# Sheaf layer of a graph kernel: 20 of 125 columns summed by one-hot matmuls, gathers and scatter-adds in turn

## What was changed

Twenty columns of each chunk (105 to 124, `MT`) are no longer scatter-added. Their values go to `VP`. One chunk later VectorE makes the one-hots of the low and high part of their source numbers (`onehots`, `src_bits`), ScalarE multiplies the high one-hot by each of the 16 values (`tiles_act`, 16 copies a column) and TensorE adds four products a column to four banks of PSUM that stay over all chunks (`tiles_pe`). At the end the sums go to an eleventh accumulator, `acc_pe`. To make room in PSUM, `row_ps` and `hidden` share buffers, `column_sum` shares that of the transposes, and `vectors_ps` is single. To make room in SBUF, `VAL` lies in `V` and `Y` in `XY`.

Second, GpSimd's order: for k of 2 and more it first waits for `sum_rows` of k-2, and then six gathers of chunk k stand in front of each five scatter-adds of k-2, 21 times.

```diff
+MT = 20
@@ tile_buffers
+        o.OL = sb("low_onehot", [P, MT, P])
+        o.OH = sb("high_onehot", [P, MT, NT], BF16)
+        o.MV = [sb(f"placed_values{b}", [P, D, NT]) for b in range(2)]
+        o.VP = [sb(f"matmul_values{b}", [P, MT, D]) for b in range(2)]
+        o.acc = self.ps("node_sums", [P, 4, 512], c)
@@
+    def onehots(self, v, w, o, k, b):
+
+        if not first(k, 1):
+            v.wait_ge(o.s_tile, k * MT)
+        for i in range(MT):
+            v.tensor_scalar(o.OL[:, i, :], self.iota_f[:], o.LO[b][:, i:i + 1], None, ALU.is_equal)
+            ins = v.tensor_scalar(o.OH[:, i, :], self.iota_f[:, 0:NT], o.HI[b][:, i:i + 1], None, ALU.is_equal)
+        w(ins)
+        v.sem_inc(o.s_oh, 1)
+
+    def tiles_act(self, a, o, k, b):
+
+        a.wait_ge(o.s_oh, k + 1)
+        for i in range(MT):
+            if not (first(k, 1) and i < 2):
+                a.wait_ge(o.s_tile, k * MT + (i - 1))
+            r = (b * MT + i) % 2
+            for d in range(D):
+                last = self.nc.scalar.activation(o.MV[r][:, d, :], o.OH[:, i, :], ACT.Copy, scale=o.VP[b][:, i, d:d + 1])
+            last.then_inc(o.s_mv, 1)
+
+    def tiles_pe(self, pe, o, k, b):
+
+        pe.wait_ge(o.s_oh, k + 1)
+        for i in range(MT):
+            r = (b * MT + i) % 2
+            pe.wait_ge(o.s_mv, k * MT + (i + 1))
+            for m in range(4):
+                last = pe.matmul(o.acc[:, m, 0:4 * NT], o.OL[:, i, :], o.MV[r][:, 4 * m:4 * m + 4, :].rearrange("p d h -> p (d h)"),
+                                 start=first(k, 1) and i == 0, stop=False, skip_group_check=True)
+            last.then_inc(o.s_tile, 1)
@@ scatter_pool
         g.wait_ge(o.s_ixs, k + 1)
+        g.sem_inc(o.s_pass, 1)
         rounds = o.cols // PER_SET
...
             s = (b * rounds + q) % SETS
-
+            if beside is not None:
+                beside(q)
             g.wait_ge(o.s_sv, k * o.sums + -(-(q + 1) * PER_SET // 4))
@@ sheaf_edges, gpsimd
-                        for j in range(CH):
-                            g.indirect_dma_start(G[b][:, j, :], None, self.tab17, bass.IndirectOffsetOnAxis(
-                                ap=IX[b][:, j:j + 1], axis=0)).then_inc(s_g[b], 16)
-                        if not first(k, 2):
-                            self.scatter_pool(g, o, k - 2, b)
+
+                        def rows(a, n):
+                            for j in range(a, min(a + n, CH)):
+                                g.indirect_dma_start(G[b][:, j, :], None, self.tab17, bass.IndirectOffsetOnAxis(
+                                    ap=IX[b][:, j:j + 1], axis=0)).then_inc(s_g[b], 16)
+                        if first(k, 2):
+                            rows(0, CH)
+                        else:
+                            n = -(-CH * PER_SET // o.cols)
+                            self.scatter_pool(g, o, k - 2, b, beside=lambda q: rows(q * n, n))
@@ sheaf_edges, tensor
+                        if not first(k, 1):
+                            self.tiles_pe(pe, o, k - 1, 1 - b)
                         self.scatter_pe(pe, o, k)
@@ sheaf_edges, scalar
+                        if not first(k, 1):
+                            self.tiles_act(a, o, k - 1, 1 - b)
                         self.scatter_act(a, o, k, b)
@@ sheaf_edges, vector
                         v.sem_inc(s_used, 1)
+                        if not first(k, 1):
+                            self.onehots(v, w, o, k - 1, 1 - b)
+                        self.src_bits(v, w, o, srcc[:, SC:CH], b)
                         for q in range(SG):
...
-                        w(v.tensor_tensor(o.VAL[:], Q[:, :, 0:D], bcast(DD[b][:].unsqueeze(2), [P, CH, D]), ALU.mult))
+                        w(v.tensor_tensor(o.VP[b][:], Q[:, SC:CH, 0:D], bcast(DD[b][:, SC:CH].unsqueeze(2), [P, MT, D]), ALU.mult))
+                        w(v.tensor_tensor(o.VAL, Q[:, 0:SC, 0:D], bcast(DD[b][:, 0:SC].unsqueeze(2), [P, SC, D]), ALU.mult))
```

More of the change, by code:

```diff
@@ L958, in scatter_buffers @@
         o.cols, o.sums = cols, -(-cols // 4)
-        o.VAL = sb("edge_values", [P, CH, D])
+        if not find_first:
+            o.VAL = sb("edge_values", [P, CH, D])
         o.SV = [sb(f"column_sums{b}", [P, cols, D]) for b in range(2)]
@@ L967, in scatter_buffers @@
             o.DT = sb("row_change", [P, CH])
-        if find_first:
-            o.row_ps = [self.ps(f"src_row{b}", [P, 512], c) for b in range(2)]
-            o.sum_ps = self.ps("column_sum", [P, 2, 256], c)
         o.s_val, o.s_row, o.s_eq, o.s_sum, o.s_sv, o.s_ixs, o.s_chunk, o.s_pass = (sem(x) for x in (
@@ L975, in scatter_buffers, with tile_buffers @@
         return o
+    def tile_buffers(self, c, o):
+        sb, sem = (lambda n, s, d=F32: self.sb(n, s, d, c)), (lambda n: self.sem(n, c))
+        o.LOI = sb("src_bits", [P, MT], I32)
+        o.LO = [sb(f"src_low{b}", [P, MT]) for b in range(2)]
+        o.HI = [sb(f"src_high{b}", [P, MT]) for b in range(2)]
+        o.OL = sb("low_onehot", [P, MT, P])
[3 more added lines that the diff above has]
+        o.acc = self.ps("node_sums", [P, 4, 512], c)
+        o.s_oh, o.s_mv, o.s_tile, o.s_out, o.s_kept = (sem(x) for x in (
+            "onehots_ready", "values_placed", "tile_summed", "node_sums_copied", "node_sums_out"))
     def src_bits(self, v, w, o, src, b):
@@ L1017, in scatter_pe @@
                 pe.wait_ge(o.s_val, k + 1)
-            if not first(k, 1) or q >= 1:
-                pe.wait_ge(o.s_sv, k * o.groups + q)
-            for j in range(n):
-                last = pe.matmul(o.sum_ps[:, q % 2, j * D:(j + 1) * D], o.EQ[q % 2][:, j, :], o.VAL[:, 4 * q + j, :],
-                                 start=True, stop=True)
-            last.then_inc(o.s_sum, 1)
+            if q < o.sums:
+                if not first(k, 1) or q >= 1:
+                    pe.wait_ge(o.s_sv, k * o.sums + q)
+                for j in range(n):
+                    last = pe.matmul(o.sum_ps[:, q % 2, j * D:(j + 1) * D], o.EQ[q % 2][:, j, :], o.VAL[:, 4 * q + j, :],
+                                     start=True, stop=True)
+                last.then_inc(o.s_sum, 1)
             if q + 2 < o.groups:
@@ L1055, in scatter_act, with scatter_pool @@
             a.wait_ge(o.s_chunk, k - 1)
-        for q in range(o.groups):
-            n = min(4, CH - 4 * q)
-            a.wait_ge(o.s_sum, k * o.groups + (q + 1))
+        for q in range(o.sums):
+            n = min(4, o.cols - 4 * q)
+            a.wait_ge(o.s_sum, k * o.sums + (q + 1))
             self.nc.scalar.activation(o.SV[b][:, 4 * q:4 * q + n, :], o.sum_ps[:, q % 2, 0:n * D].rearrange("p (a b) -> p a b", b=D),
                                       ACT.Copy).then_inc(o.s_sv, 1)
-    def scatter_pool(self, g, o, k, b):
+    def scatter_pool(self, g, o, k, b, beside=None):
         g.wait_ge(o.s_ixs, k + 1)
+        g.sem_inc(o.s_pass, 1)
         rounds = o.cols // PER_SET
@@ L1225, in sheaf_edges @@
             D0 = sb("first_dst_rows", [P, W])
-            o = self.scatter_buffers(c, True, CH)
+            SC = CH - MT
+            o = self.scatter_buffers(c, True, SC)
+            self.tile_buffers(c, o)
             srcc = sb("src_chunk", [P, CH])
             o.SRC = srcc
-            tp = self.ps("xyT_ps", [P, 512], c)
-            pre = [self.ps(f"hidden_ps{b}", [P, 512], c) for b in range(2)]
-            vp = [self.ps(f"vectors_ps{b}", [P, 512], c) for b in range(2)]
+            o.VAL = V[:].rearrange("p c f -> p (c f)")[:, 0:SC * D].rearrange("p (c f) -> p c f", f=D)
+            tp = self.ps("xyT_sums_ps", [P, 512], c)
+            pre = [self.ps(f"hidden_row_ps{b}", [P, 512], c) for b in range(2)]
+            vp = self.ps("vectors_ps", [P, 512], c)
+            o.row_ps = pre
+            o.sum_ps = tp[:].rearrange("p (a b) -> p a b", a=2)
             s_ix = [sem(f"index_in{b}") for b in range(2)]
@@ L1284, in products @@
                             pe.wait_ge(s_xt, k * SG + (q + 1))
-                            if not first(k, 1) or q >= 2:
-                                pe.wait_ge(s_vc, k * SG + (q - 1))
+                            if not first(k, 1) or q >= 1:
+                                pe.wait_ge(s_vc, k * SG + q)
                             def second(j):
@@ L1290, in second @@
                                 for i in range(4):
-                                    last = pe.matmul(vp[q % 2][:, (4 * i + j) * 32:(4 * i + j + 1) * 32], R[j % 2][:, i * P:(i + 1) * P],
+                                    last = pe.matmul(vp[:, (4 * i + j) * 32:(4 * i + j + 1) * 32], R[j % 2][:, i * P:(i + 1) * P],
                                                      W2b[:], start=True, stop=True)
```

31 lines of the change are left out of this document (19 added, 12 removed).

## The computation

```python
xs, xd = (x[src], x[dst])
def reflection(a, b):
    h = jax.nn.relu(jnp.concatenate([a, b], axis=1) @ W1.T + b1)
    return h @ W2.T + b2
def householder(v):
    vn = v / jnp.maximum(jnp.linalg.norm(v, axis=1, keepdims=True), 1e-12)
    return jnp.eye(d)[None] - 2.0 * vn[:, :, None] * vn[:, None, :]
F_s = householder(reflection(xs, xd))
F_d = householder(reflection(xd, xs))
L_sd = -jnp.einsum('eki,ekj->eij', F_s, F_d)
```

## The kernel as it stood

| | us |
|---|---|
| median of 3 runs | 30667.15 (30660.14 to 30674.6) |
| the profiled execution's time | 30666.43 |
| its span, first to last instruction | 30664.7 |
| GpSimd (POOL) busy | 22984.6 |
| VectorE (DVE) busy | 9883.1 |
| TensorE (PE) busy | 9394.4 |
| ScalarE (ACT) busy | 1834.7 |

### Its profile

The page is one execution under the profiler, slowest core; times in us unless marked ns, Lnnn a source line. Parts: engine busy times, 40 slices in busy tenths (PEclk is TensorE's granted clock), DMA queues, the critical chain, the costliest instruction groups (busy, mean ns, idle before and its releaser), DMA issues. The chain is left out here.

```text
span 30664.7 us, 179472 instructions
## 1 busy us (share of the span) xinstructions
PE 9394.4 (31%) x51963; PEld 7918.7 (26%) x51963; DVE 9883.1 (32%) x15504; ACT 1834.7 (6%) x4735; POOL 22984.6 (75%) x19698
## 2 busy tenths in 40 slices
PE   0000001000001644444434344337766765200004
PEld 0000001000001533344333344336655654100003
DVE  1444442111112433333233333223433432333331
ACT  0000000000000100000000000001111111000000
POOL 5777775777776888888888888868888884577775
PEclk9999997555555555555555555567877876555556
DMA  2111110111111111111111111222222221566664
GB/s 74 33 28 33 33 28 20 29 29 29 26 28 14 14 8 11 11 11 11 11 11 9 11 11 11 8 35 14 12 14 14 13 10 32 170 205 205 205 205 133
DMA packets 2263178, 1387.68 MB, mean 45 GB/s; under 512 B 1145037, under 2 KB 2108962, under 8 KB 2245106
## 3 DMA queue, kind: packets, MB, share of 16 engines
q0 software_dynamic: 1331008, 603.76, 16.9%
q10 hardware_dynamic: 814800, 576.02, 6.0%
q1 hardware_dynamic: 116450, 196.97, 1.9%
HBM read 667.39 MB, written 707.96 MB: 45 GB/s over the span
## 5 line engine op out<-in xcount | busy, mean ns | idle before, releaser
L1080 POOL DMA_INDIRECT acc<-column_sums,sum_rows x5875 | 9754.5, 1660 | 1823.7 <-issue 1774.4
L669 POOL DMA_INDIRECT gathered<-gat_table,src_index x6250 | 6046.1, 967 | 2052.6 <-issue 2052.6
L1893 POOL DMA_INDIRECT gathered<-message_table,src_index x3125 | 3050.1, 976 | 987.9 <-issue 952.1
L1265 POOL DMA_INDIRECT gathered<-sheaf_table,src_index x3125 | 3003.0, 961 | 1026.0 <-issue 1025.0
L1021 PE MATMUL column_sum<-edge_values,equal_src 128*128 128x16 f32 x6250 | 1363.6, 358 | 4868.9 <-ACT column_sums L1059 3426.3
L1021 PEld LDWEIGHTS column_sum<-edge_values,equal_src 128*128 128x128 f32 x6250 | 1424.7, 332 | 4883.2 <-issue 3434.4
L517 PE MATMUL transposed<-ident,last_rows 128*128 128x128 f32 (+3 forms) x5 | 2.2, 441 | 8608.7 <-DVE sums L549 8608.7
L517 PEld LDWEIGHTS transposed<-ident,last_rows 128*128 128x128 f32 (+3 forms) x5 | 0.7, 148 | 8610.3 <-DVE sums L549 8610.3
L1034 DVE TENSOR_TENSOR equal_src<-src_row,src_chunk 128x512 f32<-128x512 f32 (+1 forms) x800 | 543.2, 679 | 4333.3 <-PE src_row L1005 4320.0
L717 DVE TENSOR_TENSOR scores<-alpha_dst,gathered 128x375 f32<-128x375 f32 (+1 forms) x50 | 34.8, 696 | 5625.1 <-DMA gathered<-gat_table,src_index 5625.1
L1005 PE MATMUL src_row<-ident,src_chunk 128*128 128x128 f32 x6250 | 1559.5, 429 | 0.0
(11 more groups left out here) (353 smaller groups left out, 18252.7 us busy)
## 6 DMA issues: line engine op xcount, KB each, us to landing
message_rows<-gathered ACTq DMA_DIRECT2D x250, 1600.0 KB, 10.5
gathered<-gat_table,src_index POOLq DMA_INDIRECT x6250
acc<-column_sums,sum_rows POOLq DMA_INDIRECT x5875, 3.0
gat_rows<-scanned ACTq DMA_DIRECT2D x25, 3375.0 KB
gat_rows<-scanned ACTq DMA_DIRECT2D x25, 2125.0 KB, 6.8
start_values<-starts SPq DMA_DIRECT2D x50, 1062.5 KB, 5.1
gathered<-sheaf_table,src_index POOLq DMA_INDIRECT x3125, 2.4
gathered<-message_table,src_index POOLq DMA_INDIRECT x3125, 2.9
```

What stands on the lines that cost most here:

```text
L669: g.indirect_dma_start(G[b][:, j, :], None, tab, bass.IndirectOffsetOnAxis(ap=IX[b][:, j:j + 1], axis=0)).then_inc(s_g[b], 16)
L1080: g.indirect_dma_start(self.acc[s * PER_SET + i], bass.IndirectOffsetOnAxis(ap=o.IXS[b][:, j:j + 1], axis=0), o.SV[b][:, j, :], None, comp ...
L1265: g.indirect_dma_start(G[b][:, j, :], None, self.tab17, bass.IndirectOffsetOnAxis(ap=IX[b][:, j:j + 1], axis=0)).then_inc(s_g[b], 16)
L1893: g.indirect_dma_start(G[b][:, j, :], None, self.qtab, bass.IndirectOffsetOnAxis(ap=IX[b][:, j:j + 1], axis=0)).then_inc(s_g[b], 16)
```

## On the chip

Faster: a run takes 2.2% less time than it did.

The changed kernel takes 29977.8 us in the median of nine runs, against 30667.0 for the kernel before in ten on the same chips: a ratio of 0.9776, 95% interval 0.9766 to 0.9786, or 689 us less. 30042 was predicted, 29935 to 30180 its range. (One of the nine runs, at 35,167 us and with TensorE at a granted clock of 0.56 where the others had 0.71, was in a slow state and is left out of the ratio.) The profiled execution took 30016.2 us, 38 above its median, so the two profiles differ by 650 us.

The account below looks back on a forecast made before the run. GpSimd was taken to bound the sheaf stage: gathers 159.0, scatter-adds 195.3, holds 24.5, switches 4.4 and one-hots 1 make 384.2 us a period. With two stalls, net 625 us less: 30,042 us, range 29,935 to 30,180.

Parts of the forecast that it names:

- Period 384.2: GpSimd's time per chunk in the sheaf stage: claimed 384.2 us after the change, for 414.7 before.
- The holds by VectorE: GpSimd instructions started inside VectorE operations last longer: claimed 24.5 us per period, plus 1 for one-hots.
- A pair of switches costs 0.22 us, twenty more per chunk 4.4: GpSimd changing between gathers and scatter-adds: first instructions of each kind run longer, adding 4.4 us per period.
- One-hots: 1 us of holds, 3 us late, 40 at 318 ns: VectorE's 40 new operations per chunk: 0.318 us each, holding GpSimd 1 us and lengthening the latency by 3.
- Copies: 300 ns, tiles 96 us, 41 sticking out: ScalarE's 20 x 16 tile copies per chunk: 300 ns each, 96 us, with 41 us not covered by VectorE's products.
- Latency 302 us, end stall 76: From gathers landing to `sum_rows`: 302 us, so GpSimd waits 76 us in front of the last scatter-adds.
- Start stall 67 us: GpSimd waits 67 us for `sum_rows` of chunk 0, before the third gather block.
- Stage 628 us shorter: Sheaf stage, first gather to last scatter-add: claimed to end 628 us earlier, at 19,395 for 20,022.7.
- Behind the stage 3 us more: After the sheaf stage an eleventh accumulator is read and added: 3.0 us.
- free switches: Rival: GpSimd's switches cost nothing, or only the first pair does; 101 us better, 29,940; chance 0.08.
- the one-hots that shut GpSimd out: Rival: VectorE's one-hots block GpSimd for their whole time; 276 us worse, 30,320; chance 0.08.
- VectorE's chain as the pace: Rival: ScalarE's tile copies delay `src_row`, VectorE's turn sets the pace, kernel slower; 31,780 at 750 ns a copy; chance 0.04.

Follow-up runs that it names:

- The order alone: Kernel before with only GpSimd's new order, five gathers before each five scatter-adds, all 125 columns scatter-added, no tiles: 30871.5 us, ratio 1.0060.
- the doubling: Changed kernel with each of the 40 one-hots of a chunk written two times: 29989.5 us, ratio 0.9775 to the kernel before.

## Afterwards

### Why the prediction was right, and where it missed

The kernel became faster by the mechanism that was forecast: GpSimd issues 20 scatter-adds a chunk fewer and remains the pace. The size was short by 64 us of 689; in the stage, where steps can be compared, by 47 of 675. Step by step:

- *GpSimd bounds the stage, before and after.* Right: no wait for `sum_rows` between the third gather block and the last scatter-adds.
- *Period 384.2.* 383.4 and 383.0, but that is in part luck, for two errors cancel. The term of 159.0 us for gathers took over the gap of 3.19 us. In the mixed blocks it isn't there: 2.9 us less. The holds by VectorE, 25.5 us with the one-hots, are 27.4 (gathers 133.8 us busy for 125 x 0.944, scatter-adds 179.4 for 105 x 1.554, less 4.6 for switches): 1.9 more. Put down to the operation inside which an instruction started, the products are 21.3 of it (21.2 predicted), the products with the lower mask (L1084) 2.6, as before, and the copies some 0.6. What grew are the scans, 2.6 for 0.7; the prediction took them over unchanged within its 3.3.
- *A pair of switches costs 0.22 us, twenty more per chunk 4.4.* Right. By place in a block the medians are 1.63, 1.58, 1.56, 1.55 for scatter-adds and 1.02, 0.98, 0.95 for gathers.
- *One-hots: 1 us of holds, 3 us late, 40 at 318 ns.* Too dear in all three. They take 8.2 us for 40, overlapping one another; of 90 instructions of GpSimd that started inside one, 25 were held by 0.08 to 0.11 us and the others by less than 0.03, 0.1 us per period in all; and they lie in VectorE's wait for `vectors_ps`.
- *Copies: 300 ns, tiles 96 us, 41 sticking out.* 267 ns, 87 us, 31 sticking out. The estimate that the prediction worked out from the Trainium skill (ScalarE: Activation LUTs, What ACT_TABLE_LOAD costs), 268 ns with the overlap of neighbours, is what the row of 288 copies shows; the mean of one, 362 ns, holds the overlap twice.
- *Latency 302 us, end stall 76.* 270.7 (18,896.3 to 19,167.0) and 45.3. Of the 31 us, 10 are the copies, 3 the one-hots that were counted as late, 5 TensorE's clock from landing to first product (82.1 us at 0.85; 87.3 at 0.79 before), and 12.5 lie behind the first comparison: from there to `sum_rows` it took 99.7 us, 112.3 before. Two things are in that. First, the 257.7 us taken from the end of the kernel before were not undisturbed, as the prediction has it. ScalarE waited for GpSimd's scatter-adds with the second column sums of chunk 24, so TensorE stood, and VectorE waited 8.42 us for its `src_row`, where 1.3 is the rule:

```profile
19557.99 0.22 ACT L1059 ACTIVATE column_sums<-column_sum 128x64 f32<-128x64 f32 x1 [70.95 <-POOLq L1077]
...
19562.20 0.69 DVE L1034 TENSOR_TENSOR equal_src<-src_row,src_chunk 128x512 f32<-128x512 f32 x1 [8.42 <-PE src_row L1005]
```

The order alone, with all 125 columns but without that wait, takes 105.0 us there, so the wait is 7 of the 12.5. Second, with 20 columns fewer to sum, TensorE has fewer `column_sum` matmuls between its `src_row` broadcasts, and VectorE waits less for these: 5 us, and 4 in chunk 0 (104.8 before, 101.1 after). Neither was in the prediction.
- *Start stall 67 us.* 67.4 in both profiles of the change: nothing of the change is in chunk 0. The match to 0.4 us is luck, as 58.4 to 67.4 occurred at other clocks of TensorE.
- *Stage 628 us shorter.* 674.8, 47 more. The end stall gives 31, 23 periods by 0.8 give 18.
- *Behind the stage 3 us more.* 9.5 more in one profile of the change, 4.2 less in the other (10,651.5 and 10,637.8 us from the last scatter-add to the end, 10,642.0 before). The term is smaller than what two profiles differ by, and isn't decided.
- *Nothing else is gained from the new order.* Right, and it was worth more attention: the prediction priced it at two stalls and 4.4 us a period, and still took it as given. Alone it makes the kernel 0.6% slower, and without it the change saves another 0.44% of the time before.

Of the rivals, free switches fell by their rows (0.22 us in every variant); the one-hots that shut GpSimd out by the doubling; VectorE's chain as the pace by 102 us of idle time per chunk.

### What to carry to other kernels

When two kinds of work of the bounding engine are woven together, ask what the order buys and what it makes due earlier: here the sums of chunk k-2 became due 125 gathers sooner, nobody needed them sooner, and two stalls, 113 us together, were the effect. Work of an engine with slack isn't free where its instructions hold those of the bound engine: seven products on VectorE, idle a quarter of the time, were worth 14 us a period on GpSimd. And a part of a latency that shrinks with the change belongs in the sum as much as one that grows; a latency that is taken as undisturbed is to be read for waits first, as 7 us of the one here were a wait for the bounding engine.

### What the runs showed of the hardware

**Which VectorE operations hold GpSimd's DMA instructions.** Counted over all rows of the stage after, without the first after a switch:

| VectorE operation | GpSimd starts inside | held over 0.3 us | mean extra |
|---|---|---|---|
| products and sums, both inputs in SBUF, 4.33 us (five lines) | 123 | 121 | 3.3 us |
| products with the lower mask, both inputs in SBUF, 0.69 us | 273 | 70 | 0.15 |
| copy 128x2000 in SBUF, 1.25 us | 17 | 17 | 0.58 |
| reductions of 128x4000, 4.32 us (three lines) | 130 | none | 0.01 |
| comparisons, one input in PSUM, 0.69 us | 272 | none | 0.01 |
| one-hots, one tensor input, 0.3 us | 90 | none | 0.03 |

A held gather ends 0.82 us after the VectorE operation and a held scatter-add 1.43 us after it, whether that is a product of 4.33 us, one of 0.69 us or the copy (the prediction read 1.55 from its two rows, which give 1.43 and 1.40). So beside an operation of 0.69 us only those that start early in it are held by over 0.3 us, and beside a one-hot of 0.3 us none can be. Yet one-hots do hold: 25 of the 90 lasted 0.08 to 0.11 us longer, while of the 272 and 130 beside comparisons and reductions none lasted even 0.03 longer. And it goes both ways, for 168 of the 1000 one-hots lasted 0.40 to 0.56 us (the median is 0.27), 154 of them started 0.5 to 0.8 us behind the start of an instruction of GpSimd. One product with its neighbours, VectorE and then GpSimd:

```profile
14001.72 4.33 DVE L1435 TENSOR_TENSOR products<-vectors 128x4000 f32<-128x4000 f32 x1
14006.07 4.32 DVE L1436 TENSOR_REDUCE norms<-products 128x250 f32<-128x4000 f32 x1
```

```profile
14001.39 1.63 POOL L1128 DMA_INDIRECT acc<-column_sums,sum_rows  x1 [0.30 <-issue]
14003.32 4.17 POOL L1128 DMA_INDIRECT acc<-column_sums,sum_rows  x1 [0.30 <-issue]
14007.79 1.55 POOL L1128 DMA_INDIRECT acc<-column_sums,sum_rows  x1 [0.30 <-issue]
14009.65 1.55 POOL L1128 DMA_INDIRECT acc<-column_sums,sum_rows  x1 [0.30 <-issue]
```

The one that started 0.33 us ahead of the product is untouched, the one inside it waits, and two that start inside the reduction just as long aren't held. The Trainium skill (SBUF — State Buffer, Who interferes with whom) says that an operation with two SBUF inputs contends with a GpSimd instruction that reads SBUF, and that one with at most one SBUF input, outside the two-port modes, doesn't, nor does a reduction. The trace agrees on the products, the comparisons and the reductions. The copy and the one-hots, with one SBUF input each, did hold; but forty one-hots in a row never shut GpSimd out for their sum, as the prediction's rival had it, since its instructions always got in: beside the 8.1 us that forty take, two starts of GpSimd are never more than 2.5 us apart.

**Scans hold too, and across several of them.** During 16 scans in 6.06 us an instruction of 0.94 us, started inside one scan of 0.45 us, took 3.03:

```profile
13663.01 6.06 DVE L1462 TENSOR_TENSOR_SCAN scanned<-same,scanned,products 128x125 f32<-128x125 f32 x16
```

```profile
13666.85 3.03 POOL L1320 DMA_INDIRECT gathered<-sheaf_table,src_index  x1 [0.30 <-issue]
```

**A gap of 3.2 us in a long run of gathers.** It comes once in every run of 125, always in front of the 114th gather, and never in runs of 63 or fewer. What it is, no run shows.
